# Where the residual's bias is added, and how flags and block ends are divided, in a graph-attention kernel

### What does this kernel compute?

```python
h_prime = (x @ weight.T).reshape(n, heads, f_out)          # 8192 x 4 x 32
alpha_src = jnp.sum(h_prime * att_src, axis=-1)
alpha_dst = jnp.sum(h_prime * att_dst, axis=-1)
C = alpha_src[None, :, :] + alpha_dst[:, None, :]
tau = adj_t * jnp.exp(jnp.maximum(0.2 * C, C))             # adj_t: 8192 x 8192 of 0 and 1
att_weights = tau / jnp.sum(tau, axis=1, keepdims=True)
z = jnp.einsum('mnh,nhf->mhf', adj_t * att_weights, h_prime)
y = _layernorm(x + z.reshape(n, heads * f_out) + bias)
```

### What was edited?

BIAS_AT moves the one addition of the bias from k = 7 to k = 26 of VectorE's loop. `vector_pairs` of the second pass gives VectorE two of the four flag tiles in units 32 to 36, in even units from 46 to 60 and in 61 to 63, and one in the others; before it was two in the units 45, 47, 50, 52, 55, 57, 60 and 62. Over the second pass that makes 48 tiles of 128 for VectorE instead of 40. The second pass multiplies its last three units block by block instead of two. The groups at the end are of 2, 3 and 3 blocks instead of 3, 3 and 2.

```diff
-    EDGE = [1, 2]
+    EDGE = [1, 3]
...
-    BIAS_AT = 7
+    BIAS_AT = 26
...
-    GROUPS = [(0, 3), (3, 3), (6, 2)]
+    GROUPS = [(0, 2), (2, 3), (5, 3)]
...
     def vector_pairs(k):
         if k < UNITS:
             return PAIRS[:1] if k > 4 and k % 2 else PAIRS[:2]
-        if k < UNITS + 12:
-            return PAIRS[:1]
-        return PAIRS[:2] if k % 5 in (0, 2) else PAIRS[:1]
+        if k < UNITS + 5 or k >= TOTAL - 3:
+            return PAIRS[:2]
+        return PAIRS[:1] if k < UNITS + 14 or k % 2 else PAIRS[:2]
```

### What does the profiler show before the change?

The page is one execution under the profiler, slowest core; times in us unless marked ns, Lnnn a source line. Parts: engine busy times, 40 slices in busy tenths (PEclk is TensorE's granted clock), DMA queues, the critical chain, the costliest instruction groups (busy, mean ns, idle before and its releaser), DMA issues.

```text
span 256.1 us, 7394 instructions; the slowest of 8 cores (251.9 to 256.1 us)
## 1 busy us (share of the span) xinstructions
PE 211.2 (82%) x3301; PEld 203.4 (79%) x3301; DVE 207.6 (81%) x312; ACT 206.0 (80%) x247; POOL 26.7 (10%) x55
## 2 busy tenths in 40 slices
PE   8999796970009999999999998979799999999900
PEld 7588385970009999999999998979699999999900
DVE  3589999910069999999999739998999999994493
ACT  2589579970009999999999999999999999996321
POOL 2027685000000000000000000000000000000021
PEclk9999999996557999999999999999999999999985
DMA  6989999999999999999400202020202020200011
GB/s 122 276 286 63 75 84 83 100 97 100 98 86 88 86 87 81 83 86 83 45 3 0 45 4 45 3 42 3 39 9 46 3 42 7 41 3 3 3 31 51
DMA packets 9632, 16.20 MB, mean 63 GB/s; under 512 B 1024, under 2 KB 3328, under 8 KB 9600
## 3 DMA queue, kind: packets, MB, share of 16 engines
q0 software_dynamic: 5616, 10.28, 44.4%
q1 hardware_dynamic: 3840, 5.31, 8.0%
q10 hardware_dynamic: 144, 0.13, 0.1%
HBM read 38.47 MB, written 0.52 MB: 152 GB/s over the span
## 4 chain that ended last, share of the span: by engine, by line
ACT 36%; DMA 25%; PE 22%; DVE 9%; issue 4%; SPq 2%; POOL 1%; POOLq 0%; DVEq 0%
ACT mask L392 33%; PE ps L358 14%; DMA x_res<-in_x_own 13%; PE ps L354 7%; DMA adj_low<-in_adj 7%; DMA x_all<-in_xT 5%; SPq L257 2%; ACT vals L432 2%; DVE mask L521 2%; DVE mask L532 2%; ACT hp L443 1%; DVE vals L627 1%; DVE fbuf L638 1%; DVE hp L736 1%; POOL adj_low L837 0%
## 5 line engine op out<-in xcount | busy, mean ns | idle before, releaser
L358 PE MATMUL ps<-vals,mask 128*128 128x132 f16 x2048 | 181.5, 220 | 0.0
L392 ACT ACTIVATE mask<-d_bc,s_all 128x1024 fp8e4<-128x1024 f32 x166 | 175.1, 1166 | 0.0
L358 PEld LDWEIGHTS ps<-vals,mask 128*128 128x128 fp8e4 x2048 | 159.9, 97 | 0.0
L354 PE MATMUL ps<-vals,adj_low 128*128 128x132 f16 x512 | 91.4, 223 | 28.3 <-DVE mask L532 28.3
L354 PE MATMUL ps<-vals,x_all 128*128 128x132 f16 x512 | 89.6, 221 | 0.0
L354 PEld LDWEIGHTS ps<-vals,adj_low 128*128 128x128 fp8e4 x512 | 49.7, 97 | 29.6 <-DVE mask L532 27.5
L521 DVE TENSOR_SCALAR mask<-d_bc,neg_s 128x1024 fp8e4<-128x1024 f32 x90 | 65.3, 746 | 0.0
L354 PEld LDWEIGHTS ps<-vals,x_all 128*128 128x128 fp8e4 x512 | 49.2, 96 | 0.0
L532 DVE SCALAR_TENSOR_TENSOR mask<-mask,adj_low 128x1024 int32<-128x1024 int32 x32 | 39.0, 1219 | 6.9 <-ACT mask L392 6.8
L532 DVE SCALAR_TENSOR_TENSOR mask<-mask,x_all 128x1024 int32<-128x1024 int32 x32 | 39.0, 1220 | 3.5 <-ACT mask L392 3.5
L432 ACT CAST vals<-fbuf 128x1056 f16<-128x1056 f32 (+1 forms) x9 | 9.1, 1015 | 22.0 <-DVE fbuf L638 22.0
(11 more groups left out here) (87 smaller groups left out, 74.4 us busy)
## 6 DMA issues: line engine op xcount, KB each, us to landing
adj_low<-in_adj POOLq DMA_DIRECT2D x16, 256.0 KB, 27.9
x_all<-in_adj POOLq DMA_DIRECT2D x16, 256.0 KB, 66.3
x_all<-in_xT SPq DMA_DIRECT2D x6, 512.0 KB, 10.7
vals<-fbuf POOLq DMA_DIRECT2D x7, 264.0 KB, 2.9
x_all<-in_xT SPq DMA_DIRECT2D x4, 256.0 KB, 9.2
x_res<-in_x_own SPq DMA_DIRECT2D x1, 512.0 KB, 32.5
out<-y SPq DMA_DIRECT2D x2, 192.0 KB, 2.0
w_in<-in_weights ACTq DMA_DIRECT2D x1, 128.0 KB, 2.8
```

What stands on the lines that cost most here:

```text
L354: nc.tensor.matmul(ps[:, b, HP * 2 * PW:SETS * 2 * PW].rearrange("p (l h v) -> p l h v", l=2, h=HP), adj_unit(u)[:, j, m], v.rearrange("p ...
L358: last = nc.tensor.matmul(ps[:, b, h * 2 * PW:(h + 1) * 2 * PW].rearrange("p (l w) -> p l w", l=2), mask8[:, k % NMASK, h, j, m], v[:, :, ...
L392: return nc.scalar.activation(mask8[:, k % NMASK, h, j, :], d_bc[:, i * HP + h, :], ACT.Sign, bias=s_all[:, at:at + 1], saturate=False)
```

### How fast was the old version?

| | us |
|---|---|
| median of 3 runs (lowest to highest) | 259.23 (258.62 to 266.56) |
| profiled execution | 257.85 |
| its span, slowest core (all cores) | 256.1 (251.9 to 256.1) |
| PE busy | 211.2 (82%) |
| VectorE (DVE) busy | 207.6 (81%) |
| ScalarE (ACT) busy | 206.0 (80%) |

### What happened to the run time?

The kernel now needs 7.6% less time.

The changed kernel takes 239.68 us (median of 4 runs, 239.03 to 240.17) beside 259.87 us for the kernel before: a ratio of 0.9236, 95% interval 0.9185 to 0.9288. Timed again on another occasion it took 238.18 us beside 257.57 us, 0.9241 (0.9214 to 0.9267). For the kernel before such spans had a median of 254.1 us in the first set (252.1 to 255.3) and of 254.3 us in the second. A span is shorter than the time of its run (238.5 us for 240.17 in the profiled execution of the changed kernel), so an expected time is compared with a span by its ratio to the kernel before.

The account below looks back on a forecast made before the run. The adjacency stream bounds the first pass, TensorE, perhaps held up by VectorE, the second: 224 - 6.2 + 0.7 + 16 gives a span of 234 to 236 us, plus about 3 us: 238 us, range 233 to 245.

Parts of the forecast that it names:

- The stall goes, but the adjacency stream takes part of the gain: First pass: VectorE's 20.49 us wait at unit 7 goes, a 1.2 us addition stays; adjacency holds DMA until about 122 us.
- 16 to 17 us gained in the first pass, with unit 31's flags packed at 124 to 125 us: End of first pass: packing moves from 141.39 us to 124 to 125, not 121, as the adjacency stream limits it.
- From unit 31's packing to the end the forecast amounts to about 110 us: After packing at 124 to 125 us: TensorE leaves the first pass near 132 us; the span ends at 234 to 236.
- The second pass is TensorE's 88.3 us, or about 3 us more where VectorE holds it up: Second pass: 32 units of 48 products, 2.76 us each; TensorE ends near 221 us, or 224 if VectorE holds it up.
- The end begins with six blocks of three units to go, and 16 us from the first group's addition to the span's end: End of second pass: first group starts with 6.2 us still to multiply, before 3.4 us; 16 us then remain.
- About 3 us from the span to the time: Whole run: the measured median was taken to lie about 3 us above the span, making 238 us of 234 to 236.
- The strongest way to no gain: Adjacency stream paces every unit and slows, longer block-by-block end waits for last flags: about 256 us; chance within 2% 0.02.

### Why was the prediction right?

Main cause. Before, VectorE stood idle for 20.49 us at unit 7 on the slowest core (15.8 to 20.5 us over the eight), until the residual's load landed at 72.71 us, and everything behind that addition in its program order stood with it. Moving the addition alone behind unit 26 took a core's span from 254.1 to 238.5 us (medians), 15.6 us, where the whole change brings 17 to 19 us. With everything but this move the span was 248.8 us, 5.3 us less. With the addition left at unit 7 and its load issued straight behind the loads of x, VectorE did not wait and the span was 234.8 us, that of the changed kernel: the cost was the wait, not the addition.

A small part of the wait's price was TensorE's clock, which the forecast does not name. TensorE made no product from 64 to 72 us, and its granted clock read 0.50, the lower of its two levels, from 64 to 80 us; it read 1.00 in every stretch from 40 to 140 us after the change. The 24 products that TensorE made from 76 to 80 us took 2.53 us of busy time; I estimate 1.2 us more than at the 57.5 ns a product of the later stretches. It was not tried alone.

- The stall goes, but the adjacency stream takes part of the gain. Right as a mechanism. Before, no wait of VectorE for an adjacency load shows on core 6, and behind the stall TensorE was busy without a gap from 80 to 146 us. After, units 16 to 31 landed 3.2 us apart (81.6 to 129.3 us on core 6) where TensorE needs 2.76 us for a unit, and VectorE waited ten times for loads, 9.0 us in total. With a quarter of the adjacency's bytes left out those waits went there, and the median span was 228.8 us where the changed kernel has 234.9 to 236.7.
- 16 to 17 us gained in the first pass, with unit 31's flags packed at 124 to 125 us. This term was mis-sized. On core 6 that packing moved from 141.39 to 131.62 us, 9.8 us: 7.1 us later than forecast, in three parts. The forecast dated the stream's end by the DMA engines' busy share, but unit 31's load had landed only at 126.6 us in the kernel before, 2.1 us behind 124.5. After, it landed at 129.3 us, 2.7 us later still (in the stretch from 124 to 126 us the DMA share was 0.37 before and 0.84 after). And the packing came 2.3 us behind that landing: VectorE's last wait for a load was that of unit 30's packing, which began at 126.82 us, and this packing, two comparisons, the low parts of the values and the next product took it 4.80 us.
- From unit 31's packing to the end the forecast amounts to about 110 us (from 124.5 to a span of 235). Measured 106.6 us on core 6, 114.7 before. Here the error ran the other way by 4 us, and so made good a part of the 7 us above, which is luck. Most of it lies at the start: the forecast left 7.5 us from that packing to TensorE's leaving the first pass (near 132 us), and it took 4.1, to 135.7 us. TensorE's gain to its first closing (the product that ends a block's sums) was 12.8 us, larger than VectorE's 9.8, since it had less left to do behind unit 31: 1.7 us from that packing to the closing, where it had been 4.7. The gain of 8.1 us is made up of these 3.0 us, 2.5 us between closings and 2.6 us behind the last one.
- The second pass is TensorE's 88.3 us, or about 3 us more where VectorE holds it up. Right in the second form: 94.6 us lie between the first and the last closing, and the first 2.4 us of it are seven more blocks of the first pass (six products each, 57.5 ns a product), so 92 us. From 146 to 176 us TensorE stood idle for 1.9 us in all, 1.8 of it waiting for VectorE's packing, while VectorE had no gap; from 184 to 204 us TensorE, VectorE and ScalarE were all busy throughout. The new division is what took ScalarE out of the way: with the old one put back VectorE waited 7.0 us for signs, closings were 97.9 us apart, and the kernel took 240.07 us beside 238.18.
- The end begins with six blocks of three units to go, and 16 us from the first group's addition to the span's end. Right: 16.2 us on core 6, and 10.3 us from the last closing to the end, 12.9 before. With the old division of flags it is 10.1 us, so the gain is that of the last units and the groups; what these two bring each was not tried alone.
- About 3 us from the span to the time. Too large: the four measured runs lie 1.7 to 1.8 us above the span of their slowest core. The 3 us set the median of the runs before against the span of one faster run, whose own distance was 1.75 us (257.85 and 256.1). The slowest spans of the four runs, 237.3 to 238.5 us, lie about 3 us above the forecast of 234 to 236, and this term hid 1.3 us of that: luck again.

The strongest way to no gain was an adjacency stream that slows without the pause and takes back both gains, the stall's and the second pass's. It took about half of the first: the stall's 20.5 us became 9.8 us at unit 31 on core 6. The time of 239.68 us was 1.7 us above the likeliest value and inside the range.

Open: the addition's move alone (15.6 us) and the rest alone (5.3 us) sum to 20.9 us, the whole change to 17.3 us between the first two traces' median spans (253.9 and 236.6) and 19.4 us on the later occasion (254.3 and 234.9). The changed kernel's own spans differ by 1.8 us between the two occasions, so no cause is named for the 1.5 to 3.6 us that are left, nor for the stream's later end.

### What carries over to other kernels?

An in-order engine that waits for a transfer stops all it has behind the wait: look for the longest idle row, ask when the data are first needed, and either use them later or issue the load earlier; both gave the same span here (234.9 to 236.7 us and 234.8 us). Price such a fix by the next thing in the way, a transfer stream or another engine. Date that stream by the landing of its last load, not by the share at which the DMA engines are busy, and add what must still run between the last arrival and the last use: here these were 4.8 and 2.3 us of an error of 7.1 us. Dividing work anew between two engines can pay where one waits for the other row after row: here removing 7.0 us of waits for signs was worth about 2 us.

### What did the runs show of the hardware?

A load of 512 KB on SyncE's queue, issued beside the adjacency stream of GpSimd's queue, took 32.5 us to land, about as long as ten adjacency units (unit 4's had landed at 40.1 us and unit 31's landed at 126.6 us: 3.2 us each), while the DMA engines stood at a share of 1.02 to 1.04 up to its landing:

```profile
x_res<-in_x_own SPq DMA_DIRECT2D x1, 512.0 KB, 32.5
```

Issued straight behind the loads of x, at 8.1 us, it landed in 18.9 and 16.5 us on two cores.

The Trainium skill, "DMA: Bandwidth & Descriptors", section "Queues, rings and completion order", has each DMA engine take turns between the queues that have work, a packet at a time. By that rule a transfer on a second queue is slowed, but not held back until the stream is through; the trace agrees in so far as this load landed at 72.6 us and the stream's last one at 126.6. The packets' order itself no run here shows.
